# Causal attention inside an eight-stage kernel: which of two score matmuls TensorE takes first on a tie

## What was changed

Two ranks in the tie-break are exchanged. Before, on equal starts, the order was: normalising step 0, ring (a first score matmul or a turn) 1, values 2, second score matmul 3. After, it is: normalising step 0, second score matmul 1, values 2, ring 3. A start is the later of TensorE's own time and the time at which the step's bank or input is free, so equal starts are the rule whenever two steps are both ready.

```diff
@@ -1266,7 +1266,7 @@
                 ready = ring_end[-3] if len(ring_end) >= 3 else 0.0
                 if stream[s][0] == "turn":
                     ready = max(ready, turn_ready[stream[s][1]])
-                options.append((max(pe, ready), 1, "ring"))
+                options.append((max(pe, ready), 3, "ring"))
             if t < len(self.tiles) and self.tile_end[t] <= j:
                 options.append((max(pe, act_end[self.tile_end[t] - 1] + 1.0), 2, "values"))
             if j < len(self.seconds):
@@ -1274,7 +1274,7 @@
                 tile = self.tiles.index((c, kt))
                 if c in peaks and (tile < 4 or t > tile - 4):
                     ready = act_end[j - 3] if j >= 3 else 0.0
-                    options.append((max(pe, ready, peaks[c]), 3, "second"))
+                    options.append((max(pe, ready, peaks[c]), 1, "second"))
             start, _, what = min(options)
             if what == "values":
                 c, kt = self.tiles[t]
```

## What the kernel has to compute

```python
x = x + _L0_attn_a_ref(...)      # 1 scan
x = x + _L0_ffn_ref(...)         # 2 routed FFN
x = x + _L0_attn_b_ref(...)      # 3 band attention
x = x + _L0_ffn_ref(...)         # 4
x = x + _L1_attn_a_ref(_layernorm(x, axis=-1), WQ, WK, WV, WO)   # 5 causal attention, 16 heads of 8
x = x + _L1_ffn_ref(...)         # 6
x = x + _L1_attn_b_ref(...)      # 7
x = x + _L1_ffn_ref(...)         # 8

def _L1_attn_a_ref(x, WQ, WK, WV, WO):
    Q, K, V = (heads(WQ), heads(WK), heads(WV))
    score = jnp.einsum('bhqd,bhkd->bhqk', Q, K) / jnp.sqrt(jnp.asarray(D_K, x.dtype))
    score = score + mask
    score = score - jnp.max(score, axis=-1, keepdims=True)
    score = jnp.exp(score)
    score = score / jnp.sum(score, axis=-1, keepdims=True)
    out = jnp.einsum('bhqk,bhkd->bhqd', score, V)
    out = out.transpose(0, 2, 1, 3).reshape(B, S, E)
    return out @ WO
```

## Baseline

| | us |
|---|---|
| three timed runs | 936.33, 945.74, 968.78 (median 945.74) |
| the profiled execution's own time | 928.8 |
| its span (slowest core, core 1; cores 919.8 to 927.1) | 927.1 |
| first to last reduction of the first scores (L1744, 152) | 239.0 to 348.3 |
| first to last exponential (L1693, 152) | 255.8 to 379.4 |

### One profiled run, no edit

How to read it: one execution, slowest core, us unless ns; L and a number is a source line. 1 busy time by engine, 2 the same in 40 slices (tenths; PEclk the granted TensorE clock), 3 DMA queues, 4 the chain that set the end, 5 groups by cost and what they waited for, 6 DMA issues and landing times. The chain is left out here.

```text
span 927.1 us, 14645 instructions; the slowest of 8 cores (919.8 to 927.1 us)
## 1 busy us (share of the span) xinstructions
PE 708.0 (76%) x5111; PEld 402.9 (43%) x5111; DVE 599.5 (65%) x1219; ACT 428.6 (46%) x854; POOL 419.9 (45%) x364
## 2 busy tenths in 40 slices
PE   3378776877899999779887897875566766887776
PEld 1011344544433342337655575642222333674465
DVE  4499534544789981377756675348999956647523
ACT  4444123323355658446643675337433324644542
POOL 3298202203131212479804784121798629814811
PEclk9689989979999999989999999979698898999888
DMA  4882000001512000101100011001666210100110
GB/s 147 256 206 73 11 1 23 12 1 30 146 36 53 28 2 2 55 13 36 37 12 13 14 35 37 1 18 48 186 203 203 89 58 21 37 12 12 25 24 11
DMA packets 21040, 51.57 MB, mean 56 GB/s; under 512 B 4572, under 2 KB 9308, under 8 KB 20444
## 3 DMA queue, kind: packets, MB, share of 16 engines
q1 hardware_dynamic: 20968, 50.64, 19.7%
HBM read 40.52 MB, written 2.82 MB: 47 GB/s over the span
## 5 line engine op out<-in xcount | busy, mean ns | idle before, releaser
L1744 DVE TENSOR_REDUCE causal_peak_parts<-psum 128x1 f32<-128x512 f32 (+3 forms) x152 | 90.5, 652 | 8.6 <-PE psum L1573 6.4
L2509 POOL TENSOR_TENSOR arena<-arena,w_minus_half 128x16 f32<-128x16 f32 x27 | 78.5, 2909 | 36.3 <-DVE arena L2362 36.3
L1693 ACT ACTIVATE arena<-psum 128x512 f32<-128x512 f32 (+1 forms) x152 | 75.6, 589 | 38.0 <-PE psum L1607 37.7
L987 POOL TENSOR_TENSOR arena<-arena 128x1024 f32<-128x1024 f32 (+1 forms) x32 | 74.0, 2345 | 19.5 <-POOLq L680 13.3
L2252 ACT ACTIVATE arena<-psum,arena 128x128 f32<-128x128 f32 x208 | 56.6, 383 | 56.4 <-DVE arena L2378 56.4
L1506 POOL TENSOR_SCALAR_AFFINE_SELECT arena<-arena 128x128 f32<-128x128 f32 (+2 forms) x88 | 30.2, 345 | 105.6 <-ACT arena L1693 102.3
L1998 PE MATMUL psum<-weights_layers,arena 128*128 128x512 f32 x108 | 60.5, 688 | 16.8 <-DVE arena L2351 9.5
L982 ACT ACTIVATE psum<-arena,weights_later 128x1024 f32<-128x1024 f32 x32 | 35.7, 1118 | 53.9 <-DVE arena L1016 52.0
L1570 PE MATMUL psum<-arena 75*128 75x512 bf16 (+3 forms) x219 | 58.0, 328 | 3.1 <-DVE causal_peak_parts L1744 1.6
L2504 POOL TENSOR_TENSOR arena<-arena 128x1024 f32<-128x1024 f32 x23 | 54.1, 2354 | 6.8 <-DVE arena L2351 6.8
L3267 PE MATMUL psum<-w_identb 128*128 128x512 bf16 x162 | 44.6, 429 | 12.7 <-issue 4.2
(11 more groups left out here) (371 smaller groups left out, 1734.5 us busy)
## 6 DMA issues: line engine op xcount, KB each, us to landing
arena<-scan_rows_large SPq DMA_DIRECT2D x32, 512.0 KB, 4.8
arena<-scan_rows_small SPq DMA_DIRECT2D x32, 256.0 KB, 4.4
arena<-arena SPq DMA_DIRECT2D x54, 130.0 KB, 2.4
weights_layers<-in_pack_layers SPq DMA_DIRECT2D x1, 3378.0 KB, 20.9
weights_later<-in_pack_later SPq DMA_DIRECT2D x1, 2094.5 KB, 12.0
causal_parts_k<-arena SPq DMA_DIRECT2D x18, 96.0 KB, 2.0
arena<-causal_parts_q SPq DMA_DIRECT2D x18, 96.0 KB
arena<-causal_parts_k SPq DMA_DIRECT2D x6, 288.0 KB
```

Of the source, the lines that this page charges most:

```text
L987: pool.tensor_tensor(inputs[i % 4][:, span], lane(k, i % LANES)[:, span], DU[:, i // J, span], ALU.mult).then_inc(input_up.sem, 1)
L1693: act.activation(probs_of(t)[:, heads[0]:heads[0] + len(heads), lo - half * BANK:hi - half * BANK], place, ACT.Exp, scale=SCALE).then_inc( ...
L1744: dve.tensor_reduce(part[:, heads[0]:heads[0] + len(heads), qt, part_of:part_of + 1].rearrange("p h a -> p (h a)"), place[:, 0:len(heads) ...
L2509: pool.tensor_tensor(RN[:, s4, :], SS[:, s4, :], k.minus_half[:, 0:2 * HEADS], ALU.pow).then_inc(rn_in.sem, 1)
```

## Timing with the edit

Change in run time: +2.8%.

| | before | after |
|---|---|---|
| timed, median (lowest to highest) | 941.04 us (933.68 to 968.78), 4 runs | 961.69 us (954.16 to 974.61), 4 runs |
| span of the profiled execution, slowest core | 927.1 | 952.4 |
| mean span of its eight cores | 924.8 | 947.9 |
| start to the stage's first L1709, mean of eight cores | 228.3 | 230.6 |
| the stage, first L1709 to last L1764, mean of eight cores | 158.7 | 176.8 |

The ratio is 1.0282, with a 95% interval of 1.0249 to 1.0316; like every ratio here it compares undisturbed runs only and so is not the ratio of the medians. Of the 23.1 us by which the mean span grows, 18.1 lie in the causal stage. Another 2.3 lie ahead of it, where the change can do nothing, and the last 2.7 behind it. In all profiles of this study the part ahead of the stage averages between 228.2 and 230.9 us, so that share is scatter.

What follows compares the result with a forecast made beforehand. VectorE's maxima were taken to set the pace in the one stage affected; 15 us lost less 10 us gained gave 5 us more on undisturbed runs near 940 us, so 946 us, between 930 and 964 us.

Steps and rivals of the forecast that it cites:

- a gain of 10 us: Causal stage's tail: 18 backlog exponentials at 0.556 us each run earlier, taking 10 us off if maxima keep pace.
- a loss of 15 us: Three long chunks ahead of the last: VectorE loses some 5 us in each; afterwards ScalarE waits for maxima.
- VectorE's maxima set the pace: Causal stage, 285 to 345 us: VectorE is busy 56.05 of 60 us, while ScalarE gets only 76 instructions through.
- a backlog of 18 exponentials: Tail after the last maximum: 56 exponentials left, the last two chunks hold 38; 18 come from the chunk before.
- little room for the maxima: Exponentials with their value matmuls keep TensorE busy 23.75 of 25 us in the tail, leaving the ring little room.
- 12 to 15 reductions: During a long chunk's 27 exponentials, 15 us, VectorE gets this many reductions where it would have done 22.
- The prediction's rival: Full starvation of the ring: long chunks lose about 10 us, short ones 3; near 968 us; slower over 2%: chance 0.17.

## Review

### Why the prediction was wrong

It forecast 946 us and no change beyond 2%, from a gain of 10 us and a loss of 15 us. The kernel took 961.69 us, near the top of the stated range of 930 to 964 us and 2.8% more than before.

The main cause is the loss. Two kinds of score matmul share TensorE: the first kind goes into a ring of three banks and feeds VectorE's maxima, the second kind feeds ScalarE's exponentials, and the value matmuls follow those. Since the change the ring comes behind both others on a tie, VectorE waits for it, and the reductions to maxima stretch from 109.3 to 137.8 us. The shorter tail gives back 10.5 us of that.

- **That VectorE's maxima set the pace, and that a backlog of 18 exponentials could leave the tail for 10 us: right.** The tail after the last maximum shrank from 31.1 to 20.6 us, by 10.5, and 37 exponentials were left in it in place of 56.
- **That exponentials with their value matmuls leave TensorE little room for the maxima: right.** Where the exponentials run, 300 to 310 us, TensorE is busy 9.96 of 10 us, ScalarE 9.32 and VectorE 2.67; where they have run out, 280 to 290 us, VectorE is busy 9.76 and ScalarE not at all. The two engines, which used to overlap, alternate.
- **The loss of 15 us, 5 in each of three long chunks and none in the short ones: mis-sized, and this is the step that failed.** It measured 28.5 us. The estimate was that VectorE still gets 12 to 15 reductions in the time of a long chunk's 27 exponentials, in place of 22; by that count itself a chunk loses 7 to 10 reductions of 0.679 us, or 4.8 to 6.8 us, and the prediction took nearly the least. In the trace 11 begin during the 27 exponentials that start at 329.21 us, and VectorE waits 8.6 us there; in those of the next long chunk, from 355.44 us on, it waits 3.40 + 1.39 + 1.22 + 2.17 = 8.2 us. The exponentials of the first long chunk and of the short one behind it follow without a gap (290.53 to 312 us) and cost 11.9 us of waits for TensorE, and two short chunks ahead of them, set at nothing, cost 5.0. Together that is 33.7 us, where the kernel before has 5.5 us of such waits between its first exponential and its last reduction: 28.2 us more, nearly the whole loss. With the tail the sum in the stage is 28.5 - 10.5 = 18.0 us, as the mean of the cores shows (158.7 to 176.8), and not 5. The prediction's rival, that the ring gets almost nothing while exponentials are ready (a loss of 38 us less the 10), was the nearer case.

What makes the loss is the place of the ring behind both others, and not the preference for exponentials over maxima alone. With second matmuls ahead of the ring but the ring ahead of the values the kernel took 934.34 us, ratio 0.9971: the reductions take 8.9 us more and the tail gives 10.5 back. With the ring behind the values alone it took 937.51 us, ratio 1.0021. With the ring behind both, and values ahead of second matmuls, it took 960.02 us, ratio 1.0198. So of the 28.5 us 8.9 come with exponentials going ahead of maxima, which the shorter tail pays for, and 19.6 only when the ring also falls behind the values. The one order left, ring, second, values, was not run.

The order is fixed when the program is built, so each score matmul for the maxima waits its turn behind what stands ahead of it even while VectorE is idle. The Trainium skill, in "PSUM — Partial Sum Buffer", section "Engine vs sequencer instructions", says that matmuls start and complete in program order. No run here shows that by itself.

The doubled score matmuls (some of the first kind are issued twice: 98 extra matmuls against 27 before) looked like a second cost and were not. With the changed order and only the old doublings the kernel took 973.63 us, ratio 1.0340, and the granted clock stood at 0.50 for whole stretches (290 to 300 us) in which the changed kernel holds 1.00; the stage took 194.9 us in place of 176.8. In this order the extra matmuls save 18.1 us. In the traces the clock stays at 1.00, the 2.4 GHz level, where 11 matmuls are issued in 2 us, and falls to 0.50, the 1.2 GHz level, after a stretch with 5. The Trainium skill, in "TensorE: Matmul & The Clock Gate", section "What's actually happening", says that the throttled clock is the default and that activity releases it. The two traces agree with that.

About 5 us of the growth of the mean span lie outside the stage, 2.3 ahead of it, where the order of the matmuls is not yet at work, and 2.7 behind. The part behind takes 540.6 us in the changed kernel, 537.7 in the kernel before and 536.5 in the one with the changed order and the old doublings, so the order alone is not the cause; the cause stays open.

### What to carry to other kernels

When two chains of work share an engine and one feeds a third engine that sets the pace, ask what is left of the shared engine while the preferred chain runs at its own full pace: here second score matmuls alone left room (0.9971), with their value matmuls they did not (1.0282). Rank the feeder of the engine that sets the pace ahead of at least one of the others. Here it did slightly better ahead of the value matmuls, with a stage of 157.2 us, than ahead of the second score matmuls, with 161.0. A higher busy share of TensorE says little by itself: it rose from 76% to 78% of the span in the slower kernel, which issues 71 more doubled matmuls.

### What the runs showed of the hardware

- In the changed order matmuls that compute nothing new were worth 18.1 us (a stage of 176.8 us in place of 194.9), while they kept the granted clock at 1.00; with only the 27 doubled matmuls of the kernel before in that order, a score matmul of the first kind took 394 ns in the mean in place of 326.
- TensorE shows 9.96 of 10 us busy where the exponentials run (81 matmuls) and still 8.87 where only maxima do (51 matmuls): its busy time hardly tells the two apart, while VectorE's (2.67 and 9.37 us) and ScalarE's (9.32 and 0.79) do.
